# Output projection and feed-forward product in three float32r passes, residuals in place, new step tables

## The chip, the cores and the metric

One Trainium2 chip, all 8 of its cores. Each core runs the same program on its own 4 of the 32 sequences (256 of 2048 tokens); nothing is exchanged. The metric is the device time in microseconds of the slowest core; shorter is better.

## What is computed

Two gated layers in a row, each an attention part and a feed-forward part, all in float32, with a layer norm before each part:

```python
x = x + tanh(g_xattn[0]) * L0_xattn(layernorm(x), ctx, ctx)   # 16 heads, 4 superposed maps, then out @ Wo.T + bo
x = x + tanh(g_ffn[0])   * L0_ffn(layernorm(x))               # x @ W.T + bias + 8 low-rank adapters
x = x + tanh(g_xattn[1]) * L1_xattn(layernorm(x), ctx, ctx)   # linear attention, softmax over features and over keys
x = x + tanh(g_ffn[1])   * L1_ffn(layernorm(x))               # x @ W_up.T + one of 4 experts per token
```

x is 32 x 64 x 512. The change touches `out @ Wo.T` of the first line and the whole product of the second, both 256 x 512 by 512 x 512 on a core.

## The kernel before, in words

A core's 256 tokens are two pairs of sequences, a pair being 128 partitions. Everything fits in SBUF at once; each weight is loaded once. There are no loops to speak of: the program is a list of named steps, and five tables at the head of the file (TENSOR, VECTOR, SCALAR, GPSIMD, LOADS, L51 to L75) say in which order each engine takes them. A step has a kind and numbers (the pair, or sequence and half). The same name on two engines is one step's two sides: TensorE fills a PSUM region (3 wide ones of two banks, 2 narrow ones of one), the other engine empties it. `place_tiles` gives regions by the order of TENSOR. Every engine works through its table in order, so a step that waits holds all that is behind it.

Kinds that the prediction speaks of:

- k1 (step kw): the first key weight, split on ScalarE and VectorE; kl: logits of the second layer's keys, followed by a maximum (VectorE), an exponential (ScalarE) and a transposition kt; k, q, v: first layer projections; km, qm: keys and queries in high and low parts.
- sm: scores for their maximum; VectorE reduces them (L590), copies the 32 values to `max_twice` (L598), TensorE transposes that (mt, L1040), VectorE makes `max_t` of it (L608); ss: the scores proper; w, wt: weighting by values.
- at, o: transposition of the attention output and the output projection (`project`, L945: four float32 matmuls of 128x512); ft, f: the same for the feed-forward product; lf: adapters added into its weight `wf_t`. n, i, b: layer norm on VectorE, reciprocal root on GpSimd, bias into the residual on GpSimd.
- xh, xl: high and low part of the normed x for the second layer (`x_split`, L637 on VectorE, L423 on GpSimd); ql, qs, qp, qt: its query logits, shift by maximum, division by the denominator on GpSimd (L479), transposition; y: attention output; sq, yn, rt: its norm (L663 to L665), spread and multiplied in; uw: high and low part of the last weight (`wu_hi` on ScalarE, `wu_lo` on GpSimd, L471), then z, u, ux: routing and the last product.

The product u is made of three float32r products already, as is kl of two. A float32r high part is a rounding copy on ScalarE, the low part a subtraction:

```python
            def rest_of(out, whole, high):

                return nc.gpsimd.tensor_tensor(out, whole, high.bitcast(F32), ALU.subtract)
```

Of the kernel before, what the change touches and what calls it, by code (L numbers as in the profile page):

```python
# [51 lines left out]
kl00 kl01 kt00 kl10 kt01 kl11 kt10 kl20 kt11 k kl21 kt20 kc0 kl30 kl31 xt0 xt1 kt21 q1 kt31 q0 kt30 km kc1 qm v1 v0  # L52
sm00 sm01 vm0 mt00 ss00 sm10 vm1 mt01 sm11 mt10 ss01 ss10 mt11 w0 ss11 sm20 lf0 w1 mt20 wt0 sm21 wt1 sm30 lf1 at0 mt21
o0 ss20 ss21 mt30 sm31 ft0 w2 mt31 f0 ss30 ss31 w3 wt2 wt3 ql00 ql01 at1 qs00 o1 ql10 qs01 qt00 ft1 ql11 qs10 f1 qs11
vo qt01 g0 g1 qt10 ql20 qt11 ql21 qs20 ql30 qs21 ql31 y00 qs30 qt20 qs31 y01 qt21 sq0 qt30 qt31 rt0 y10 y11 ut0 sq1 z0
# [3 lines left out]
kw kl00 id sx1 kl01 kt00 kl10 n01 kl11 kl20 sx0 bi n00 kl21 mx k kl30 xt0 kl31 km qm sm00 mt00 sm01 sm10 mt01 mt10  # L59
sm11 mt11 sm20 w0 lf0 mt20 wt0 wt1 sm21 mt21 lf1 sm30 o0 n10 mt30 sm31 w2 mt31 f0 n20 xl0 wt2 wt3 ql00 ql01 qs00 o1  # L60
n11 ql10 qs01 ql11 qs10 f1 qs11 n21 g0 xl2 g1 ql20 ql21 qs20 ql30 ql31 qs21 qs30 qs31 yn0 rt0 n30 yn1 z0 rt1 n31 ux00
ux01 z1 ux10 ux11
""".split()
SCALAR = """
th ch0 kw ch1 kl00 kl01 ch2 kl10 kt01 kl11 kt10 ch3 kl20 kt11 kl21 kt20 kc0 xt1 kl30 kl31 q1 kt21 kt31 kt30 q0 km kc1
qm v1 v0 ss00 lu vm0 ss01 ss10 ss11 vm1 w1 at0 qw ss20 ss21 ft0 ss30 ss31 xh0 xh1 w3 at1 qs00 qs01 ft1 qt00 qs10 uw
qs11 vo qt01 xh2 xh3 qt10 qt11 qs20 qs21 y00 qs30 qs31 qt20 y01 qt21 sq0 qt30 qt31 y10 y11 ut0 sq1 uh0 zt0 ut1 uh1 zt1
""".split()
GPSIMD = """
cl0 cl1 i01 cl2 i00 b01 b00 cl3 vx qw b10 i10 i20 xl1 qp00 i11 b11 qp01 qp10 i21 qp11 xl3 qp20 qp21 qp30 qp31 uw i30  # L70
ul0 i31 ul1
""".split()
LOADS = """
c0 scalars k1 wo1 c1 x1 const gate c_t x0 wk part q1 biases la wq lora_up wv wo wv1 lb0 wf wu
# [116 lines left out]
def build(nc, t):  # L191
    with ExitStack() as ctx:
# [5 lines left out]


# [37 lines left out]
        x, xn = sb("x", [P, PAIRS, D]), sb("xn", [P, PAIRS, D])  # L237
        x3 = x
# [680 lines left out]
        def _(pe):  # L919
# [177 lines left out]
            for step in TENSOR:  # L1097
# [60 lines left out]
                if k == "o":  # L1158
                    wait_loaded("wo")
                    wait_read(pe, f"at{n}")  # L1160
                    done = project(tile[:], attn_t[:, pair].rearrange("p (k n) -> p k n", k=KC), wo_t)
# [133 lines left out]
```

## Time and profile before

| | us |
|---|---|
| three runs: median (lowest to highest) | 168.93 (168.44 to 168.99) |
| the profiled execution, own time | 169.12 |
| its span, first to last instruction of the slowest core | 167.3 |
| spans of the 8 cores | 164.8 to 167.3 |
| TensorE busy, share of the span | 147.8, 88% |
| VectorE, ScalarE, GpSimd busy | 102.3, 79.8, 47.6 |

The span is that of the slowest core (core 0); 1.82 us of the execution's time lie around it. A matmul's busy time is modelled and overlaps its neighbours, so the chain of waits is read for what TensorE costs, and the busy table only for where it is idle. Two levels of TensorE's clock occur, 2.4 GHz (granted clock 1.00) and 1.2 GHz; a mean between them is a stretch with both.

### The profile page before, as it was taken

Reading aid. Unit: us, or ns where it says so; the run is one execution under the profiler, and the core shown is the slowest. Engines: PE = TensorE matmul, PEld = TensorE weight load, DVE = VectorE, ACT = ScalarE, POOL = GpSimd, SP = SyncE. Lnnn points to the kernel's source line nnn. Section 1 sums busy time; section 2 is a strip of 40 time slices with the busy share of each in tenths; the row PEclk is TensorE's granted clock in tenths of the full one; section 3 lists DMA queues with packets and bytes.
Section 4 is the critical chain, followed back from the end, with each engine's and each line's share of the span. In section 5 each row is a group of like instructions: output and inputs, shape, how many; then the busy total and the mean of one; then the engine's idle time right before and its main releaser. Section 6 shows DMA issues by size and latency. Waiting matters only on the chain.

```text
span 167.3 us, 3044 instructions; the slowest of 8 cores (164.8 to 167.3 us)
## 1 busy us (share of the span) xinstructions
PE 147.8 (88%) x1170; PEld 109.1 (65%) x1170; DVE 102.3 (61%) x171; ACT 79.8 (48%) x132; POOL 47.6 (28%) x54
## 2 busy tenths in 40 slices
PE   7369799999999999999799968999799980999993
PEld 6148588488856888868366655566576670569792
DVE  0186580960008997549887359598978919606622
ACT  3435970356499934561214171267834793042300
POOL 3523059200000000000205040368733698023320
PEclk9956999999999999999999999999999999579968
DMA  4799200999100000510000050000000000000001
GB/s 83 194 280 302 95 4 0 312 283 316 47 4 0 0 0 6 178 76 0 4 0 0 4 215 35 0 4 2 0 4 0 0 2 0 4 2 0 31 31 63
DMA packets 4206, 10.80 MB, mean 65 GB/s; under 512 B 1216, under 2 KB 1984, under 8 KB 3424
## 3 DMA queue, kind: packets, MB, share of 16 engines
q1 hardware_dynamic: 4192, 10.61, 20.7%
q8 instruction: 9, 0.15, 0.4%
q14 instruction: 5, 0.04, 0.1%
HBM read 10.08 MB, written 0.52 MB: 63 GB/s over the span
## 4 chain that ended last, share of the span: by engine, by line
PE 71%; DVE 13%; ACT 6%; issue 4%; DMA 3%; SPq 0%; POOL 0%; ACTq 0%; DVEq 0%
PE ps_narrow L947 8%; PE ps_narrow L933 8%; PE ps_wide L926 7%; PE ps_narrow L1088 6%; PE ps_narrow L983 4%; PE ps_wide L941 4%; PE ps_wide L1203 3%; PE ps_wide L1026 3%; DVE attn L622 3%; DMA k<-in_k_dram 3%; PE ps_wide L1070 2%; PE ps_narrow L1002 2%; DVE rnorm L663 2%; PE ps_narrow L926 2%; PE ps_wide L955 2%
## 5 line engine op out<-in xcount | busy, mean ns | idle before, releaser
L479 POOL TENSOR_TENSOR q_exp<-q_exp,q_rden 128x1024 f32<-128x1024 f32 x8 | 15.3, 1920 | 15.7 <-DVE q_rden L657 15.7
L818 ACT ACTIVATE ke<-ps_wide,neg_max_k 128x512 f32<-128x512 f32 x16 | 10.8, 687 | 12.2 <-DVE neg_max_k L568 12.2
L847 ACT ACTIVATE probs<-ps_wide 128x1024 f32<-128x1024 f32 x8 | 8.0, 1025 | 17.3 <-PE ps_wide L1033 17.3
L423 POOL TENSOR_TENSOR q_l<-q,q_h 128x512 fp32r<-128x512 f32 x1 | 1.3, 1271 | 52.0 <-issue 52.0
L568 DVE TENSOR_REDUCE neg_max_k<-ps_wide 128x2 f32<-128x1024 f32 x8 | 9.8, 1219 | 9.8 <-PE ps_wide L966 9.8
L560 DVE SCALAR_TENSOR_TENSOR kz_lo<-ps_wide,const,kz_hi 64x512 fp32r<-64x512 f32 x8 | 5.7, 747 | 12.7 <-ACT kz_hi L809 12.6
L926 PE MATMUL ps_wide<-const,ke 128*128 128x128 f32 x64 | 9.5, 298 | 2.4 <-ACT ke L818 2.4
L856 ACT ACTIVATE q_exp<-ps_wide 128x1024 f32<-128x1024 f32 x8 | 8.2, 1026 | 6.8 <-PE ps_wide L1070 6.8
L590 DVE TENSOR_REDUCE neg_max<-ps_wide 128x16 f32<-128x1024 f32 x8 | 9.8, 1220 | 2.6 <-PE ps_wide L1013 2.5
L926 PEld LDWEIGHTS ps_wide<-const,ke 128*128 128x128 f32 x64 | 8.3, 156 | 4.6 <-issue 2.2
L654 DVE TENSOR_REDUCE q_den<-q_exp 128x16 f32<-128x1024 f32 x8 | 9.7, 1209 | 1.2 <-ACT q_exp L856 1.2
L965 PE MATMUL ps_wide<-c_split,k_h 128*128 128x512 f32 x16 | 7.8, 485 | 2.6 <-DVE k_l L705 2.6
L1088 PE MATMUL ps_narrow<-q_t,g_t 128*64 128x256 f32 x64 | 10.1, 477 | 0.0
L648 DVE TENSOR_REDUCE q_max<-ps_wide 128x16 fp32r<-128x1024 f32 x8 | 9.5, 1203 | 1.0 <-PE ps_wide L1062 0.9
L793 ACT ACTIVATE q_t<-ps_wide 128x1024 f32<-128x1024 f32 x8 | 8.1, 1024 | 3.2 <-PE ps_wide L926 2.4
L926 PE MATMUL ps_wide<-const,q_exp 128*128 128x128 f32 x64 | 8.5, 276 | 1.0 <-POOL q_exp L479 0.9
L793 ACT ACTIVATE ke_t<-ps_wide 128x1024 f32<-128x1024 f32 x7 | 7.1, 1028 | 4.3 <-PE ps_wide L926 2.5
L663 DVE TENSOR_SCALAR rnorm<-rnorm 128x8 f32<-128x8 f32 x2 | 4.1, 2050 | 8.1 <-ACT rnorm L909 8.1
L926 PEld LDWEIGHTS ps_wide<-const,q_exp 128*128 128x128 f32 x64 | 7.0, 142 | 2.5 <-issue 2.3
L442 POOL TENSOR_TENSOR rstd<-mv,eps 128x1 f32<-128x1 f32 x8 | 1.7, 207 | 24.5 <-DVE mv L490 15.2
L1061 PE MATMUL ps_wide<-q_h,x_split 128*128 128x512 f32 x16 | 7.1, 445 | 1.5 <-issue 1.5
L1088 PEld LDWEIGHTS ps_narrow<-q_t,g_t 128*64 128x64 f32 x64 | 5.4, 173 | 4.3 <-issue 3.3
(156 smaller groups left out, 363.5 us busy)
## 6 DMA issues: line engine op xcount, KB each, us to landing
wk_t<-in_wk_dram SPq DMA_DIRECT2D x1, 1024.0 KB, 10.3
wq_t<-in_wq_dram SPq DMA_DIRECT2D x1, 1024.0 KB, 6.2
wv_t<-in_wv_dram SPq DMA_DIRECT2D x1, 1024.0 KB, 8.8
wo_t<-in_wo_dram SPq DMA_DIRECT2D x1, 1024.0 KB, 11.4
wf_t<-in_wf_dram SPq DMA_DIRECT2D x1, 1024.0 KB, 4.8
wu_t<-in_wu_dram SPq DMA_DIRECT2D x1, 1024.0 KB, 4.7
biases<-in_biases_dram SPq DMA_DIRECT2D x1, 514.0 KB, 10.2
c<-in_c_dram SPq DMA_DIRECT2D x2, 256.0 KB, 4.1
```

The lines of the kernel that those rows point to most:

```text
L479: signal(nc.gpsimd.tensor_tensor(*queries_and_denominators(buffer), ALU.mult), q_prob_ready[buffer])
L568: nc.vector.tensor_reduce(neg_max_k[:, b, 2 * u:2 * u + 2], region(step)[:], AX.X, ALU.max, negate=True).then_inc(kmax_ready, 1)
L590: own.link(nc.vector.tensor_reduce(neg_max[:, b, u], region(step)[:].rearrange("p a (x k) -> p (a x) k", k=S), AX.X, ALU.max, negate=True))
L648: nc.vector.tensor_reduce(q_max[:, buffer], region(step)[:].rearrange("p n (h d) -> p (n h) d", d=DH), AX.X, ALU.max, negate=True).then_in ...
L654: own.link(nc.vector.tensor_reduce(q_den[:, buffer], by_head(q_exp[buffer][:]), AX.X, ALU.add))
L793: empty(step, nc.scalar.activation(dst, src, ACT.Copy))
L818: exp = nc.scalar.activation(ke[:, u, jj], region(step)[:, jj], ACT.Exp, bias=neg_max_k[:, b, 2 * u + jj:2 * u + jj + 1], accum_out=den_k[ ...
L856: empty(tile_of(step), nc.scalar.activation(q_exp[buffer][:], flat(region(tile_of(step))[:]), ACT.Exp))
L926: mm = nc.tensor.transpose(tile[:, columns(j)], src(j), ident)
L933: mm = nc.tensor.matmul(tile[:, columns(n, TOK)], w[:, k, columns(2 * int(number(step)) + n)], rhs[:, k, :], start=k == 0, stop=k == KC - 1)
L947: mm = nc.tensor.matmul(tile, lhs[:, k, :], rhs[:, k, :], start=k == 0, stop=k == KC - 1)
L1088: mm = nc.tensor.matmul(tile[columns(b, S), 0:D // 2], g_t[:, pair, b, j, :], q_t[:, b, j, columns(side, D // 2)], start=j == 0, stop=j == ...
```

## The change

It replaces the float32 product of `project` by three float32r products (high by high, high by low, low by high: 12 matmuls in place of 4). The weight Wo is split once (`oh` on ScalarE, `ol` on GpSimd, 128x2048), the feed-forward weight in two halves (`fh`, `fl`) after the adapters are in it. The transposed activations, which ScalarE copied out of PSUM, are now copied there as high parts and read a second time by VectorE, which subtracts. To fit in SBUF, low parts take the place of what they are made from, and x1, x2 become x itself. The step tables and the order of loads are new.

```diff
 LOADS = """
-c0 scalars k1 wo1 c1 x1 const gate c_t x0 wk part q1 biases la wq lora_up wv wo wv1 lb0 wf wu
+c0 k1 scalars c1 lora_up gate x1 const part x0 c_t wv1 wk biases q1 lb0 wq wv la wo wf wu wo1
 """.split()
...
-        x3 = x
+        x1 = x2 = x3 = x
...
+                if k == "ol":
+                    pool.wait_ge(wo_hi_ready, 1)
+                    pool.wait_ge(loaded["wo"], 16)
+                    signal(rest_of(flat(wo_l[:]), flat(wo_t[:]), flat(wo_h[:])), wo_lo_ready)
+                if k == "fl":
+                    wait_read(pool, f"lf{n[0]}")
+                    pool.wait_ge(wf_hi_ready[n[0]], 1)
+                    some = columns(n[0], 2)
+                    signal(rest_of(flat(wf_l[:, some]), flat(wf_t[:, some]), flat(wf_h[:, some])), wf_lo_ready)
...
+            def low_of(step, low, high, hi_ready):
+
+                pair = int(number(step))
+                wait_full(dve, step)
+                dve.wait_ge(hi_ready[pair], 1)
+                empty(step, nc.vector.tensor_tensor(low, region(step)[:], high.bitcast(F32), ALU.subtract))
...
+                if k == "at":
+                    wait_full(act, step)
+                    nc.scalar.activation(attn_h[:, n[0]], region(step)[:], ACT.Copy).then_inc(attn_hi_ready[n[0]], 1)
...
+                if k == "oh":
+                    act.wait_ge(loaded["wo"], 16)
+                    wait_full(act, "km")
+                    wait_full(act, "qm")
+                    nc.scalar.activation(flat(wo_h[:]), flat(wo_t[:]), ACT.Copy).then_inc(wo_hi_ready, 1)
+                if k == "fh":
+                    wait_read(act, f"lf{n[0]}")
+                    some = columns(n[0], 2)
+                    nc.scalar.activation(flat(wf_h[:, some]), flat(wf_t[:, some]), ACT.Copy).then_inc(wf_hi_ready[n[0]], 1)
...
-            def project(tile, lhs, rhs):
+            def project(tile, high, low, w_high, w_low):
+
                 for k in range(KC):
-                    mm = nc.tensor.matmul(tile, lhs[:, k, :], rhs[:, k, :], start=k == 0, stop=k == KC - 1)
+                    nc.tensor.matmul(tile, high[:, k, :], w_high[:, k, :], start=k == 0, stop=False)
+                    nc.tensor.matmul(tile, high[:, k, :], w_low[:, k, :], start=False, stop=False)
+                for k in range(KC):
+                    mm = nc.tensor.matmul(tile, low[:, k, :], w_high[:, k, :], start=False, stop=k == KC - 1)
                 return mm
...
                 if k == "o":
-                    wait_loaded("wo")
+                    pe.wait_ge(wo_lo_ready, 1)
                     wait_read(pe, f"at{n}")
...
                 if k == "f":
                     wait_read(pe, f"ft{n}")
-                    wait_read(pe, "lf0")
-                    wait_read(pe, "lf1")
+                    pe.wait_ge(wf_lo_ready, 2)
```

The tables move steps at three places that matter here. **GpSimd, second half of the program**, where it divides the query exponentials and splits the last weight. Before (L479 is qp, the second L423 is uw):

```order
L479 TENSOR_TENSOR q_exp<-q_exp,q_rden 128x1024
L423 TENSOR_TENSOR x_split<-xn,x_split 64x512
L479 TENSOR_TENSOR q_exp<-q_exp,q_rden 128x1024 x4
L423 TENSOR_TENSOR wu_lo<-wu_t,wu_hi 128x2048
L442 TENSOR_TENSOR rstd<-mv,eps 128x1
L443 TENSOR_TENSOR rstd<-rstd,minus_half 128x1
```

and in the change (L501 is qp, L436 the subtraction):

```order
L501 TENSOR_TENSOR q_exp<-q_exp,q_rden 128x1024
L436 TENSOR_TENSOR wu_lo<-wu_t,wu_hi 128x2048
L436 TENSOR_TENSOR x_split<-xn,x_split 64x512
L501 TENSOR_TENSOR q_exp<-q_exp,q_rden 128x1024 x4
L455 TENSOR_TENSOR rstd<-mv,eps 128x1
L456 TENSOR_TENSOR rstd<-rstd,minus_half 128x1
```

The weight's low part moved from behind the last division to ahead of the fourth sequence's x_split and four divisions.

**GpSimd, from the end of the key stage to the first x_split**, where before there stood only q1's low part and the small steps. In the change:

```order
L436 TENSOR_TENSOR wo_l<-wo_t,wo_h 128x2048
L476 TENSOR_TENSOR x<-x,biases 128x512
L436 TENSOR_TENSOR wf_l<-wf_t,wf_h 128x1024
L455 TENSOR_TENSOR rstd<-mv,eps 128x1
L456 TENSOR_TENSOR rstd<-rstd,minus_half 128x1
L461 TENSOR_TENSOR gate_r<-rstd,tanh_g 128x1
L436 TENSOR_TENSOR wf_l<-wf_t,wf_h 128x1024
L436 TENSOR_TENSOR q_l<-q,q_h 128x512
L476 TENSOR_TENSOR x<-x,biases 128x512 x2
```

Three subtractions are new; the biases of pair 0 and 1 moved here from the start of the program, and the second half of wf_l stands behind the first layer norm's three small steps.

**VectorE around the first output projection.** Before (L598 ends an sm, L608 is mt, L774 lf1, L631 o0):

```order
L598 COPY max_twice<-neg_max 128x2x16
L608 TENSOR_TENSOR max_t<-ps_wide,const 128x256
L774 TENSOR_TENSOR wf_t<-wf_t,ps_wide 128x1024
L590 TENSOR_REDUCE neg_max<-ps_wide 128x16
L598 COPY max_twice<-neg_max 128x2x16
L631 SCALAR_TENSOR_TENSOR x<-ps_narrow,tanh_g,x 128x512
```

and in the change:

```order
L627 COPY max_twice<-neg_max 128x2x16
L602 TENSOR_TENSOR attn_l<-ps_narrow,attn_h 128x512
L619 TENSOR_REDUCE neg_max<-ps_wide 128x16
L627 COPY max_twice<-neg_max 128x2x16
L807 TENSOR_TENSOR wf_t<-wf_t,ps_wide 128x1024
L637 TENSOR_TENSOR max_t<-ps_wide,const 128x256
L660 SCALAR_TENSOR_TENSOR x<-ps_narrow,tanh_g,x 128x512
```

The low part of the attention output is new there, and the adapter addition and max_t moved behind the next reduction.

## Rows read from the trace of the kernel before

**Rows 1.** Windows: stretch, length, busy PE, PEld, DVE, ACT, POOL, clock, DMA.

```profile
107.90:121.70 13.80, 12.22 (x122) 8.73 (x121) 12.78 (x20) 10.19 (x11) 10.56 (x11) 1.00 0.01 2
...
136.70:150.00 13.30, 8.53 (x47) 5.24 (x48) 7.43 (x10) 3.96 (x7) 5.89 (x5) 0.74 0.01 2
```

**Rows 2.** Timeline around 137 us: start, duration, engine, line, form.

```profile
137.15 4.50 POOL L423 TENSOR_TENSOR wu_lo<-wu_t,wu_hi 128x2048 fp32r<-128x2048 f32 x1
...
137.76 3.93 DVE L663 TENSOR_SCALAR rnorm<-rnorm 128x8 f32<-128x8 f32 x1 [3.46 <-ACT rnorm L909]
...
142.53 1.08 PE L926 MATMUL ps_narrow<-const,attn_t 128*128 128x128 f32 x4 [4.13 <-DVE attn_t L665]
```

**Rows 3.** Chain that ended last, pieces of y (L1088).

```profile
127.64 1.88 PE ps_narrow L1088 x16
...
143.62 6.13 PE ps_narrow L1088 x32
```

**Rows 4.** Chain that ended last, the start, and one float32r matmul of 128x512.

```profile
1.64 4.33 DMA k<-in_k_dram
...
21.41 6.94 PE ps_wide L941 x32
...
28.34 0.23 PE ps_wide L965
```

**Rows 5.** Timeline of the first 33 us, VectorE.

```profile
22.11 0.49 DVE L522 TENSOR_SCALAR biases<-biases,tanh_g 128x512 f32<-128x512 f32 x1
...
32.04 1.22 DVE L536 TENSOR_TENSOR k_raw<-ps_wide,part 128x1024 f32<-128x1024 f32 x1
```

**Rows 6.** Groups by line: busy and mean ns, idle before.

```profile
L897 ACT ACTIVATE wu_hi<-wu_t 128x2048 fp32r<-128x2048 f32 x1 | 1.9, 1910 | 0.0
...
L583 DVE TENSOR_TENSOR g_t<-ps_wide,rden_k 128x512 f32<-128x512 f32 x2 | 1.4, 691 | 0.1
...
L423 POOL TENSOR_TENSOR wu_lo<-wu_t,wu_hi 128x2048 fp32r<-128x2048 f32 x1 | 4.5, 4503 | 0.0
```

**Rows 7.** Timeline of the score stage.

```profile
60.56 0.84 ACT L828 ACTIVATE v_raw<-ps_narrow,part 128x256 f32<-128x256 f32 x2 [1.45 <-PE ps_narrow L933]
...
65.64 0.18 DVE L598 COPY max_twice<-neg_max 128x32 f32<-128x32 f32 x1
...
67.66 0.33 PE L1040 MATMUL ps_wide<-const,max_twice 128*128 128x128 f32 x1
```

**Rows 8.** Chain that ended last, around the first output projection.

```profile
80.61 1.24 DVE neg_max L590
...
82.50 3.49 PE ps_narrow L947 x8
```

**Rows 9.** Timeline from the first output projection to the feed-forward product.

```profile
87.60 0.18 DVE L490 BATCH_NORM_AGGREGATE mv<-stats 128x2 f32<-128x6 f32 x1
...
90.87 3.67 PE L947 MATMUL ps_narrow<-wf_t,xn_t 128*128 128x512 f32 x8
```

**Rows 10.** Timeline: the low parts of x_split and the query logits that need them.

```profile
98.45 0.69 DVE L637 TENSOR_TENSOR x_split<-xn,x_split 64x512 fp32r<-64x512 f32 x1 [0.70 <-ACT x_split L801]
...
119.03 2.05 POOL L479 TENSOR_TENSOR q_exp<-q_exp,q_rden 128x1024 f32<-128x1024 f32 x1 [0.62 <-DVE q_rden L657]
...
120.19 1.44 DVE L637 TENSOR_TENSOR x_split<-xn,x_split 64x512 fp32r<-64x512 f32 x1
...
121.23 1.55 POOL L423 TENSOR_TENSOR x_split<-xn,x_split 64x512 fp32r<-64x512 f32 x1
...
121.73 0.47 PE L1061 MATMUL ps_wide<-q_h,x_split 128*128 128x512 f32 x1 [1.46 <-issue]
...
124.97 0.50 PE L1061 MATMUL ps_wide<-q_h,x_split 128*128 128x512 f32 x1
```

**Rows 11.** Groups by line of the query stage.

```profile
L654 DVE TENSOR_REDUCE q_den<-q_exp 128x16 f32<-128x1024 f32 x8 | 9.7, 1209 | 1.2 <-ACT q_exp L856 1.2
...
L909 ACT ACT_TABLE_LOAD x1 | 1.3, 1283 | 0.0
```

More of the change, by code:

```diff
@@ L51 @@
 TENSOR = """
[L52 to L55, printed above, removed]
+kl00 kl01 kt00 kl10 kt01 kl11 kt10 kl20 kt11 k kt20 kl21 kc0 xt0 kt21 kl30 xt1 kl31 q1 kt30 q0 kt31 km qm kc1 v0 v1
+sm00 vm0 sm01 mt00 sm10 ss00 vm1 mt01 mt10 sm11 ss01 ss10 mt11 w0 ss11 sm20 lf0 w1 mt20 wt0 wt1 sm21 lf1 at0 sm30 mt21
+o0 ss20 ss21 mt30 sm31 ft0 w2 mt31 f0 ss30 ss31 w3 wt2 wt3 ql00 ql01 at1 ql10 qs00 o1 qs01 ql11 qs10 qt00 ft1 f1 qs11
+vo g1 g0 qt01 qt10 ql20 qt11 ql21 qs20 qs21 ql30 ql31 y00 qs30 qt20 qs31 y01 qt21 qt30 sq0 qt31 rt0 y10 y11 ut0 sq1 z0
 rt1 u0 zt0 ux00 ut1 ux01 z1 u1 zt1 ux10 ux11
@@ L58 @@
 VECTOR = """
[L59 to L62, printed above, removed]
+kw kl00 kl01 kt00 kl10 sx0 kl11 sx1 mx kl20 id k n01 n00 bi kl21 xt0 kl30 kl31 km qm sm00 mt00 sm01 sm10 mt01 mt10
+sm11 mt11 sm20 w0 lf0 mt20 wt0 wt1 sm21 at0 sm30 lf1 mt21 o0 n10 mt30 sm31 ft0 w2 mt31 f0 n20 xl0 wt2 wt3 ql00 at1
+ql01 qs00 ql10 o1 n11 qs01 ft1 qs10 ql11 f1 qs11 n21 g1 xl2 g0 ql20 ql21 qs20 ql30 qs21 ql31 qs30 qs31 yn0 rt0 n30 yn1
+z0 rt1 n31 ux00 ux01 z1 ux10 ux11
 """.split()
 SCALAR = """
[L65 to L67 removed]
+ch0 ch1 kw ch2 kl00 kl01 th kl10 kt01 kl11 kt10 kl20 kt11 ch3 kl21 kt20 kc0 xt1 kl30 kt21 kl31 kt30 q1 q0 kt31 km kc1
+qm v0 v1 oh vm0 ss00 lu ss01 ss10 ss11 vm1 w1 fh0 qw at0 fh1 ss20 ss21 ft0 ss30 ss31 xh0 xh1 w3 at1 qs00 qs01 uw ft1
+qs10 qs11 qt00 vo xh2 xh3 qt01 qt10 qt11 qs20 qs21 y00 qs30 qs31 qt20 y01 qt21 sq0 qt30 qt31 y10 y11 ut0 sq1 uh0 zt0
+ut1 uh1 zt1
 """.split()
 GPSIMD = """
[L70 to L71 removed]
+vx cl0 cl2 cl1 cl3 i01 i00 ol b00 fl0 i10 fl1 qw b10 b01 i20 xl1 qp00 i11 qp01 b11 qp10 i21 qp11 uw xl3 qp20 qp21 qp30
+qp31 i30 ul0 i31 ul1
 """.split()
 LOADS = """
[L74 removed]
+c0 k1 scalars c1 lora_up gate x1 const part x0 c_t wv1 wk biases q1 lb0 wq wv la wo wf wu wo1
 """.split()
@@ L197, in sb, with in_one_place @@
             return scope.enter_context(nc.sbuf_tensor(name, shape, dt))
+        def in_one_place(first, then):
+            with ExitStack() as before:
+                one = sb(*first, scope=before)
+            return one, sb(*then)
         ps = {f"wide{n}": ctx.enter_context(nc.psum_tensor(f"ps_wide{n}", [P, 2, D], F32)) for n in range(WIDE_REGIONS)}
@@ L1158, in _ @@
                 if k == "o":
[L1159 removed]
+                    pe.wait_ge(wo_lo_ready, 1)
                     wait_read(pe, f"at{n}")
[L1161 removed]
+                    done = project(tile[:], *(part[:, pair].rearrange("p (k n) -> p k n", k=KC) for part in (attn_h, attn_l)), wo_h, wo_l)
                 if k in ("ft", "ut"):
```

42 lines of the change are left out of this document (28 added, 14 removed).

## The prediction

> **What bounds the kernel now.** I read the busy table and the windows first: TensorE is what the program waits for, busy for 12.22 of 13.80 us in the query stage, but for only 8.53 of 13.30 us late in the program, and there its mean clock is 0.74 [rows 1]. The timeline shows why. VectorE's floor on the norm, 8 values a partition, lasts 3.93 us, from 137.76 to 141.69; GpSimd's low part of the last weight, `wu_lo`, runs from 137.15 to 141.65 [rows 2]. Both end together, so the small operation was held until the large one was over. TensorE idled 4.13 us for it, and the reader should see in the chain what came after: 32 records of L1088 took 6.13 us, where 16 took 1.88 at full clock, so 3.76 would have done [rows 3]. That one collision costs some 6 us, more than the float32 products that the change is about.
>
> **The products.** A projection holds the chain for 3.49 us [rows 8]. A float32r matmul of the same 128x512 takes 0.23 [rows 4]; twelve are 2.8. That is 0.65 us less, four times: 2.6 us of TensorE. What is added: 1.91 us of ScalarE for each of two weights' high parts, 4.50 of GpSimd for each low part [rows 6] (Wf's in two halves), and four subtractions from PSUM on VectorE of 128x512, by the nearest row of that size and kind 0.69 each [rows 6]. The ScalarE copies of the activations were there before.
>
> Does the saving reach the end? VectorE's chain ends the wait there, not TensorE: its reduction runs from 80.61 to 81.85 and the first projection starts at 82.50 [rows 8]. With `attn_l` after the reduction and its small copy, it starts at about 82.85 and ends at 85.65, 0.3 early. For f0, `wf_l`'s second half stands behind the small steps of a layer norm whose statistics were ready at 87.78 [rows 9]; three such steps are about 0.9, the half is 2.25, so f0 may start at 90.95, against 90.87 before [rows 9]. A small copy of VectorE (sm31) is ready at about 89.9 and, if held like the norm's, goes at 90.95; the feed-forward low part after it puts f0 at 91.9, its end at 94.7, 0.2 late. For pair 1, at1 adds 0.7 in a VectorE queue that is full, and ft1's low part stands behind a query reduction and denominators; f1 starts some 0.5 late and ends 0.15 early. On f's end hangs all that follows (residual, norm, x_split, logits). So of 2.6 us I count **0.0** as kept. Ends: -2.6 (all kept), +1.5 (two more queue places late by 0.7).
>
> **The long subtraction of Wo.** ScalarE finishes v at 61.40 [rows 7]; `oh` takes 1.91, so `ol` runs on GpSimd from 63.3 to 67.8, in time for o0. But this is the stage in which VectorE's 32-value copies from SBUF to SBUF feed the transpositions. One stood at 65.64, used at 67.66 [rows 7]. Now it comes at about 66.2 and, held like the norm's operation of 8 values [rows 2], ends at 68.0; the next reduction (1.24) and copy come after, so mt10 is at 69.6, and ss01, which needs the one before and its max_t, runs nearly 2 us late; as sm11 has moved up in the gap, sm20 is late by 1.45. What waits behind: TensorE's whole queue, then w0, wt and VectorE's chain above. I take **+1.45**; without the hold the new order costs 0.15, and at most the copy waits 2.2. The trace shows no copy of this form against a long GpSimd operation, only the norm's; it is nearest.
>
> The Trainium skill, SBUF — State Buffer, section "SBUF: two separate sides", says that VectorE in a two-port mode and GpSimd take an exclusive lock, the one that starts first holding it for its whole instruction, and names the fp32 copy from SBUF to SBUF as such a mode. By that rule the copy waits and the sum stands; if the copy were no such case, the sum would be 1.3 lower. The norm's rows agree with the rule to 0.05 us.
>
> **The start.** k1's load is issued at 1.64 and lands 4.33 later [rows 4], behind the scalars and in front of wo1's small packets. It is now issued 0.5 earlier and wo1 is last. I take kl00 1.0 us earlier; the reductions and exponentials behind it then move as a chain to k, which took 6.94 from 21.41 [rows 4]. There the new order gives back: VectorE takes k_raw (1.22), two normalisations and four bias operations ahead of kl21's maximum [rows 5]; with 0.49 as the price of each of the four big ones, kt21 is ready 0.75 after TensorE wants it. **-0.25**, between 0 and -2.3 (if TensorE's clock, low in part of that chain, stays up, another 2). Loads: wk comes behind some 0.2 MB more, which I count at nothing, as k needs it only near 20 us; wf and wu wait on the same steps as before; wo1, now behind wu, is needed some 20 us later. x in place, the biases' move and q1's are free: GpSimd is idle there. Their cover gone, a bias costs 1.3.
>
> **The end.** `wu_lo` now runs right after the division that ends at 121.08 [rows 10]: from 121.1 to 125.6. The x_split behind it, 1.55 at 121.23 before [rows 10], ends at 127.1, and ql30, at 124.97 before [rows 10], goes at 127.2: 2.2 late. This is half filled, since qs21 has moved ahead of it. From there: two logits, y00, qs30, then exponential, denominators (1.21 and 0.25 [rows 11]) and a division of 1.9 on GpSimd twice; the last division ends at 137.7, where it ended at 137.15 [rows 2]. After it GpSimd has nothing. The table load (1.28 [rows 11]) ends near 138.0, the norm's small operations are not held, and rt0 starts at 139.2 instead of 142.53 [rows 2]: **-3.3**, that is 3.76 of held time less 0.45 given back. TensorE then idles about a us at a time rather than 4.13, and the two y of pair 1 take 3.8 instead of 6.13 [rows 3]: **-2.3**. Ends: -6.5 (all of it and a faster u1), 0 (below).
>
> **Sum.** -0.25 + 1.45 + 0.0 - 3.3 - 2.3 = -4.4, from 169.12 (span 167.3 and 1.82 around it): 164.7. The profiled execution is 0.2 above the median, so 164.5 against 168.93.
>
> **Rivals.**
> - *The clock falls all the same* before y10: from 135 on TensorE has transpositions and tiny matmuls only. For: before, it fell in such a stretch. Against: that stretch had 4.13 us of idle, and the one from 115.8 to 121.7, as thin and with 1.46 of idle [rows 10], kept a clock of 1.00 [rows 1]. Then 2.3 are lost: 166.8. Chance 0.22.
> - *The small copies aren't held*: 1.3 less, 163.2. Only the norm's row speaks to it. Chance 0.12.
> - *The early clock stays up*, as idle ahead of kl00 shrinks: 2.2 less, 162.3. Chance 0.10.
> - *Slower: `wu_lo` takes the port ahead of pair 1's first x_split on VectorE.* Before, that operation (0.69 unhindered) lasted 1.44, having waited from 120.19 for the division that ended at 121.08 [rows 10]. It is ready 0.9 ahead of that end now; if it comes later than the end, it waits for 4.50 instead: ql20 goes from 121.7 to 126.2, ql30 3.2 later than in my forecast, and after 5.9 us of idle TensorE runs the next stretch at half clock, 2.3 as in rows 3. 164.5 + 3.2 + 2.3 = 170.0. It decides at 0.9 us of delay between two queues. Chance 0.08.
> - *The hold only changes its partner*: the last division, not `wu_lo`, meets the norm, and the late ql30 eats the rest; 168.8. Chance 0.04.
>
> **Numbers.** My case has 0.44, the rest as given. About 0.3% is what a measurement here can tell from no change. Faster by more: 0.44 + 0.22 + 0.12 + 0.10 = 0.88; within: 0.04; slower: 0.08. The range runs from 161.9 (the early clock, with a little of the products kept) to 168.0 (the clock's fall, with 1.2 us of the products' upper end). Time 164.5.
>
> **What would show it.** The norm's floor at some 0.2 us and TensorE's idle ahead of rt0 at about one; y10 and y11 at 3.8 together; projections of 2.8; `ol` beside one max_twice copy of some 1.8 us; `wu_lo` from 121 on, with x_split (L436) right behind and TensorE idle about a us before ql30; kl00 near 6.5. Wrong would be: a small VectorE operation of 2 us or more where I have none, f0 or f1 ending over 1 us from before's place, or a clock of 1.2 GHz after 127.

## The result and the profile after

The changed kernel takes 165.91 us (165.71 to 165.97, 4 runs); the kernel before, on the same chip, 168.96 (168.44 to 169.09, 4 runs). The ratio of the two is 0.9823 (0.9801 to 0.9845). The forecast was 164.5 in a range of 161.9 to 168.0.

The profiled execution took 165.94 us; its slowest core is core 3 with a span of 164.2 us, and the others lie between 161.4 and 164.2. TensorE is busy for 142.0 us (147.8 before), VectorE 102.4, ScalarE 83.9, GpSimd 56.7.

The timeline of core 3 late in the program, VectorE and then TensorE; the columns are start, duration, engine, line, operation, and in brackets the idle time ahead and who ended it:

```profile
142.16 0.17 DVE L692 TENSOR_SCALAR rnorm<-rnorm 128x8 f32<-128x8 f32 x1 [3.40 <-ACT rnorm L958]
...
143.17 0.63 PE L975 MATMUL ps_narrow<-const,y_sq 128*128 128x128 f32 x4 [0.73 <-DVE y_sq L694]
144.10 3.67 PE L1141 MATMUL ps_narrow<-q_t,g_t 128*64 128x256 f32 x32 [0.30 <-ACT q_t L826]
```

This answers to [rows 2, 3]: the floor on the norm takes 0.17 us and not 3.93, TensorE idles 0.73 us ahead of rt0 and not 4.13, and y10 and y11 take 3.67 and not 6.13. GpSimd's `wu_lo` lies 20 us earlier, ahead of its x_split:

```profile
121.54 2.05 POOL L501 TENSOR_TENSOR q_exp<-q_exp,q_rden 128x1024 f32<-128x1024 f32 x1 [0.62 <-DVE q_rden L686]
123.55 5.01 POOL L436 TENSOR_TENSOR wu_lo<-wu_t,wu_hi 128x2048 fp32r<-128x2048 f32 x1
128.71 1.26 POOL L436 TENSOR_TENSOR x_split<-xn,x_split 64x512 fp32r<-64x512 f32 x1
```

The other end of the forecast, the long subtraction of Wo beside the copies that feed the transpositions (GpSimd, then VectorE, then TensorE, around 65 us):

```profile
62.11 4.58 POOL L436 TENSOR_TENSOR wo_l<-wo_t,wo_h 128x2048 fp32r<-128x2048 f32 x1 [34.97 <-ACT wo_h L906]
...
64.88 1.85 DVE L627 COPY max_twice<-neg_max 128x32 f32<-128x32 f32 x1
...
68.22 0.30 PE L1093 MATMUL ps_wide<-const,max_twice 128*128 128x128 f32 x1 [1.05 <-DVE max_twice L627]
```

The copy took 0.18 before [rows 7]. It starts while `wo_l` runs and ends with it (66.73 and 66.69). A second copy, at 90.69, lasts 1.05 beside `wf_l`.

Two rows that nobody forecast. The windows of the stretch from o1 to the end of f1, core 3 and core 0 of the same execution; the columns are window, length, busy time (and instructions) of PE, PEld, DVE, ACT and POOL, granted clock, DMA:

```profile
105.70:118.30 12.60, 10.90 (x45) 8.54 (x46) 10.14 (x14) 5.35 (x5) 7.89 (x7) 0.86 0.01 2
...
105.90:117.00 11.10, 9.39 (x45) 7.45 (x46) 10.18 (x14) 5.39 (x5) 6.80 (x7) 1.00 0.01 2
```

On core 3 the clock fell to 1.2 GHz inside f1, which took 4.57 us; on core 0 it stayed at 2.4 GHz and f1 took 3.0. Two of the 8 cores had this fall, and one of them is the slowest core; TensorE idled 1.59 us ahead of f1 on all eight. And on core 0 ahead of the second pair's query logits:

```profile
120.14 1.16 PE L1045 MATMUL ps_wide<-vo_t,kc 64*64 64x64 f32 x64 [1.85 <-ACT vo_t L830]
121.23 1.96 PE L975 MATMUL ps_wide<-const,q_exp 128*128 128x128 f32 x16
123.82 0.50 PE L1114 MATMUL ps_wide<-q_h,x_split 128*128 128x512 f32 x1 [0.63 <-DVE g_t L612]
```

ql20 starts 6.86 us behind the end of f1; before it was 5.9 (115.8 to 121.73).

In some executions, whatever the kernel, some of the cores show a lower clock for long stretches and the time is some per cent longer, so every time and ratio below is that of the others, of which e1 has one, the kernel before two on e1's chip, and c0 and e3 three each. To compare kernels that ran on different chips, and cores whose loads landed at different times, the program is cut at five points that every trace shows. The table has, for each stretch, the median over the 8 cores of the profiled execution (in e1, c0 and e10 one with such cores, two to four of the eight; A to D are hardly touched by them), worked out from the timeline's rows; where the clock did not fall, the cores of a kernel agree within 0.1 us in A, B, C and D (e1's B within 0.2; e16 is told below).

| kernel | first product with max_twice, at | A: to the end of f1 | B: to the end of the last division | C: to y10 | D: y10 and y11 | E: to the end |
|---|---|---|---|---|---|---|
| before | 64.3 | 52.2 | 21.4 | 6.4 | 5.9 | 16.2 |
| changed | 62.9 | 53.9 | 22.9 | 2.9 | 3.7 | 16.1 |
| e1_early_wu_lo | 63.9 | 52.2 | 25.0 | 2.9 | 3.7 | 16.1 |
| e2_late_wu_lo | 62.9 | 53.9 | 22.8 | 6.3 | 5.9 | 16.1 |
| e3_float32_products | 63.2 | 53.0 | 23.0 | 2.9 | 3.7 | 16.8 |
| e4_copy_by_reduce | 63.2 | 52.1 | 22.9 | 2.9 | 3.7 | 18.8 |
| c0_changed_again | 62.9 | 53.9 | 22.9 | 2.9 | 3.7 | 16.8 |
| e5_vo_before_qt00 | 64.1 | 53.9 | 22.9 | 2.9 | 3.7 | 16.1 |
| e8_qt01_before_g | 63.5 | 53.9 | 23.0 | 2.9 | 3.7 | 16.2 |
| e10_loads_as_before | 64.4 | 53.9 | 22.9 | 2.9 | 3.7 | 16.1 |
| e12_query_stage_as_before | 62.9 | 53.9 | 21.4 | 2.5 | 3.7 | 17.7 |
| e13_both | 63.0 | 52.1 | 21.4 | 2.5 | 3.7 | 17.6 |
| e16_both_and_ft1 | 63.0 | 53.6 | 21.4 | 2.5 | 3.7 | 17.6 |
| e15_wu_lo_behind_xl3 | 63.6 | 52.2 | 21.4 | 2.5 | 3.7 | 16.1 |

A of e16 has the clock's fall inside f1 on five of the cores; without it, it is 52.0. A and B are where the change loses (1.7 and 1.5 us), the start, C and D where it gains (1.4, 3.5 and 2.2). Two columns are less sure than the others, as the clock decides them core by core: the start (the same loads and the same early steps give 62.9 in c0 and 64.1 in e5) and E (16.1 and 16.8 for one and the same kernel, changed and c0).

### The profile page after: what moved, and what is told of

Same layout as the page of the kernel before. It is cut to its first block, busy times and chain, and to the rows that moved or that the text cites. A ratio compares the mean times of both kernels' runs of the same rounds, so it can differ in the third digit from the quotient of the medians.

```text
span 164.2 us, 3092 instructions; the slowest of 8 cores (161.4 to 164.2 us)
## 1 busy us (share of the span) xinstructions
PE 142.0 (86%) x1186; PEld 110.1 (67%) x1186; DVE 102.4 (62%) x175; ACT 83.9 (51%) x135; POOL 56.7 (35%) x57
## 4 chain that ended last, share of the span: by engine, by line
PE 66%; DVE 16%; ACT 7%; issue 7%; DMA 2%; POOL 0%; ACTq 0%; DVEq 0%
PE ps_narrow L982 9%; PE ps_wide L975 6%; PE ps_narrow L1141 5%; PE ps_narrow L1036 4%; PE ps_wide L990 4%; PE ps_narrow L997 3%; DVE neg_max L619 3%; DVE attn L651 3%; PE ps_narrow L998 3%; PE ps_narrow L1000 3%; PE ps_wide L1079 3%; PE ps_narrow L975 3%; PE ps_wide L1255 2%; PE ps_wide L1008 2%; PE ps_wide L1018 2%
## 5 line engine op out<-in xcount | busy, mean ns | idle before, releaser
L501 POOL TENSOR_TENSOR q_exp<-q_exp,q_rden 128x1024 f32<-128x1024 f32 x8 | 15.3, 1921 | 12.1 <-DVE q_rden L686 12.1
L436 POOL TENSOR_TENSOR wo_l<-wo_t,wo_h 128x2048 fp32r<-128x2048 f32 x1 | 4.6, 4579 | 35.0 <-ACT wo_h L906 35.0
L436 POOL TENSOR_TENSOR c_split<-c,c_split 64x512 fp32r<-64x512 f32 x4 | 5.1, 1266 | 15.8 <-ACT c_split L834 15.5
L436 POOL TENSOR_TENSOR wf_l<-wf_t,wf_h 128x1024 fp32r<-128x1024 f32 x2 | 4.7, 2354 | 10.9 <-ACT wf_h L910 10.9
L1141 PE MATMUL ps_narrow<-q_t,g_t 128*64 128x256 f32 x64 | 7.6, 383 | 0.3 <-ACT q_t L826 0.3
L982 PE MATMUL ps_narrow<-xn_t,wq_t 128*128 128x256 f32 x32 | 7.3, 381 | 0.0
```

Of the source, the lines that this page charges most:

```text
L501: signal(nc.gpsimd.tensor_tensor(*queries_and_denominators(buffer), ALU.mult), q_prob_ready[buffer])
L982: mm = nc.tensor.matmul(tile[:, columns(n, TOK)], w[:, k, columns(2 * int(number(step)) + n)], rhs[:, k, :], start=k == 0, stop=k == KC - 1)
L1141: mm = nc.tensor.matmul(tile[columns(b, S), 0:D // 2], g_t[:, pair, b, j, :], q_t[:, b, j, columns(side, D // 2)], start=j == 0, stop=j == ...
```

## The experiments

Chips differ, so times are read beside those of the kernel before on the same chip: e1 to e4 ran on one (before: 170.0), c0, e5, e8 and e10 on a second (170.2), e12, e13, e15 and e16 on a third (169.8). Differences are read from the stretches above first.

### Is it the one move?

**e1_early_wu_lo**: the kernel before, and nothing but this.

```diff
-... qp11 xl3 qp20 qp21 qp30 qp31 uw i30
+... qp11 uw xl3 qp20 qp21 qp30 qp31 i30
```

> The kernel before, with one step moved: GpSimd's low part of the last weight (wu_lo) right after the fourth division instead of behind the last one, as the change has it; nothing else of the change. Theory (the gain is the collision at the norm): the floor on the norm falls from 3.93 us to about 0.2, TensorE's idle ahead of rt0 from 4.13 to about 1 us, y10 and y11 take about 3.7 instead of 6.13; rt0 comes some 2 to 3 us earlier, and the time is 163 to 165 us, 4 to 6 below the kernel before. If so, most or all of the change's gain is this one move, and the products and the rest give nothing or cost. Rival (the gain is spread over products, order and start): this kernel gains at most 1.5 us, 167.5 or more.

167.51 us in a single run, where the kernel before has 169.97 and 170.05: 2.5 gained, which neither the theory (4 to 6) nor the rival (at most 1.5) had. The hold is gone (the floor takes 0.17 us, C is 2.9, D 3.7), but rt0 and y10 come no earlier than before: what C and D give, 5.7 us, B takes back by 3.6. The timeline of TensorE and GpSimd, core 3, tells why:

```profile
125.97 1.26 POOL L423 TENSOR_TENSOR x_split<-xn,x_split 64x512 fp32r<-64x512 f32 x1
...
127.33 0.47 PE L1061 MATMUL ps_wide<-q_h,x_split 128*128 128x512 f32 x1 [2.42 <-issue]
127.64 0.46 PE L1062 MATMUL ps_wide<-q_l,x_split 128*128 128x512 f32 x1
127.90 0.63 PE L1061 MATMUL ps_wide<-q_h,x_split 128*128 128x512 f32 x1
128.33 0.63 PE L1062 MATMUL ps_wide<-q_l,x_split 128*128 128x512 f32 x1
```

ql30 waits 2.42 us for the x_split that stands behind `wu_lo`, and matmuls of 128x512 then come 0.43 us apart (127.90 and 128.33) instead of 0.23: the clock fell to 1.2 GHz, on all six cores whose clock was otherwise undisturbed (the other two, cores 0 and 1, were at 0.81 from 88 on). So one edit both makes the gain and loses more than half of it.

**e2_late_wu_lo**: the changed kernel with `uw` behind qp31 again.

> The changed kernel with that one step moved back: wu_lo behind the last division again, all else as changed. Theory: the collision with the norm's small operations returns (floor of about 4 us), TensorE idles some 4 us ahead of rt0 and runs y10 and y11 at half clock; the time is 168 to 171 us, 2 to 5 above the changed kernel and within 1.5 of the kernel before. The x_split of pair 1 and ql30 come up to 2 us earlier, which is lost at the norm. Rival (products and order carry the gain): 166 to 167, still under the kernel before by 2 or more.

172.9 us, ratio to the kernel before 1.016 (1.011 to 1.022): slower than it, and by 2.9 us where the expectation allowed 1.5. C and D are back at before's 6.4 and 5.9, and the floor is held again (core 3):

```profile
141.94 3.56 DVE L692 TENSOR_SCALAR rnorm<-rnorm 128x8 f32<-128x8 f32 x1 [3.40 <-ACT rnorm L958]
```

B is 22.8 where the changed kernel has 22.9: `wu_lo` ahead of xl3 costs the changed kernel 0.1 us, not 3.6. Without the move the rest of the change loses.

**e15_wu_lo_behind_xl3**: the kernel before with `uw` one place later than in e1.

```diff
-... qp11 xl3 qp20 qp21 qp30 qp31 uw i30
+... qp11 xl3 uw qp20 qp21 qp30 qp31 i30
```

> The kernel before, with wu_lo behind the x_split of GpSimd (xl3) and ahead of the fifth division, where in the experiment e1_early_wu_lo it stood ahead of xl3. Nothing else of the change. Theory (the collision at the norm is what the change gains on, and e1 lost half of it since ql30 waited for wu_lo and xl3): the stretch from f1's end to y01 stays at before's 15.7 us, where e1's was 19.6; the last division ends within 0.5 us of before's, y10 starts 2.9 behind it where before it was 6.4, y10 and y11 take 3.7 for 6.1. Together 5.5 to 6.3 less than before: 163 to 163.6 where the kernel before takes 169. Rival A (wu_lo holds the fifth division, which ends a wu_lo late): the last division 2 us or more late, 165.5. Rival B (the clock falls somewhere else, as in e1 after y01's wait): 1.5 to 2.5 us more than the theory says.

162.85 us (162.29 to 163.98) for 169.84: ratio 0.961 (0.956 to 0.966), as the theory had it and the best of all, with no float32r product in the projections and none of the other moves. GpSimd's timeline on core 0, then VectorE and TensorE at the norm:

```profile
121.28 1.55 POOL L423 TENSOR_TENSOR x_split<-xn,x_split 64x512 fp32r<-64x512 f32 x1
122.90 4.59 POOL L423 TENSOR_TENSOR wu_lo<-wu_t,wu_hi 128x2048 fp32r<-128x2048 f32 x1
128.00 1.90 POOL L479 TENSOR_TENSOR q_exp<-q_exp,q_rden 128x1024 f32<-128x1024 f32 x1 [0.50 <-DVE q_rden L657]
...
137.75 0.17 DVE L663 TENSOR_SCALAR rnorm<-rnorm 128x8 f32<-128x8 f32 x1 [3.45 <-ACT rnorm L909]
...
139.79 3.67 PE L1088 MATMUL ps_narrow<-q_t,g_t 128*64 128x256 f32 x32 [0.40 <-ACT q_t L793]
```

GpSimd was idle there: `wu_lo` fits between the x_split and the next division, which waits 0.50 us for its denominators as if nothing had happened. A and B are before's to the tenth, C and D fall by 3.8 and 2.2. The measured gain of 7.0 is 1.0 more than that sum; where the rest is was not followed.

### What the products are worth, and the hold

**e3_float32_products**: the changed kernel's order with single float32 products.

```diff
-project(tile[:], *(part[:, pair]... for part in (attn_h, attn_l)), wo_h, wo_l)
+project(tile[:], y_sq[:, pair]..., wo_t)
```

with `oh`, `ol`, `fh`, `fl` and VectorE's at and ft gone from the tables.

> The changed kernel with its two projections as single float32 products again (no high and low parts of wo, wf and of their activations; ScalarE copies the transposed activations as before), the new step order, the in-place residuals and the early wu_lo kept. Theory (the prediction's term of 0.0 for the products, and a hold of 1.45 us by wo_l): the projections take 3.5 instead of 3.0 us, but no copy of max_twice is held, so sm20's reduction comes 1 to 1.8 us earlier; f1 starts earlier, with less idle ahead of it; the time is 0.5 to 2 us below the changed kernel, 164 to 165.4. Rival (the products are worth their 4 times 0.5 us): 1 to 2 us above it, 167 to 168.

167.01 us, ratio 0.981 (0.975 to 0.988) to the kernel before; the changed kernel, on other chips, has 0.982, so the times do not tell the two apart, and the 164 to 165.4 expected missed. A is 0.9 us shorter than the changed kernel's, E longer, as four cores were at 0.81 there. The expectation that no copy is held missed too: one still was, beside GpSimd's small subtraction q_l and a bias step that the new order puts there:

```profile
L627 DVE COPY max_twice<-neg_max x8: 180/182/1189, 61.7 to 89.4; 128x32 f32<-128x32 f32 x8
```

(shortest, median and longest in ns). That is core 2.

**e4_copy_by_reduce**: the changed kernel with the copy as a reduction over an axis of length 1.

```diff
-nc.vector.tensor_copy(max_twice[...], neg_max[:, b, u].unsqueeze(1).to_broadcast([P, 2, 16]))
+nc.vector.tensor_reduce(max_twice[...], neg_max[:, b, u].unsqueeze(1).unsqueeze(3).to_broadcast([P, 2, 16, 1]), AX.X, ALU.max)
```

> The changed kernel with the 32-value copy into max_twice on VectorE written as a maximum over an axis of length 1 (the same values out of the same input, another instruction). Theory (the copy is held until GpSimd's long subtraction ends, because it is a copy from SBUF to SBUF): the reduction is not held, it lasts under 0.3 us at 64.9 and at 90.7 where the copies lasted 1.85 and 1.05, TensorE's waits on max_twice (2.5 us in all) shrink to some 0.5, and the time is 1 to 2 us below the changed kernel, 163.9 to 164.9. Rival A (any small VectorE operation out of SBUF is held beside GpSimd): the same durations, the same time. Rival B (the copies were not on the path): the durations fall, the time stays within 0.3.

The instructions that touch `max_twice`, core 0:

```profile
L627 DVE TENSOR_REDUCE max_twice<-neg_max x8: 185/186/186, 62.3 to 89.9; 128x32 f32<-128x32 f32 x8
...
  issue: 1.0, 3
  DVE max_twice L627: 0.5, 2
```

and beside it the same GpSimd subtraction as ever:

```profile
62.60 4.59 POOL L436 TENSOR_TENSOR wo_l<-wo_t,wo_h 128x2048 fp32r<-128x2048 f32 x1 [35.27 <-ACT wo_h L906]
...
65.36 0.19 DVE L627 TENSOR_REDUCE max_twice<-neg_max 128x32 f32<-128x32 f32 x1
66.71 0.19 DVE L627 TENSOR_REDUCE max_twice<-neg_max 128x32 f32<-128x32 f32 x1
```

Nothing is held, TensorE's waits on it fall from 2.5 to 0.5 us, and A falls by 1.8, from 53.9 to 52.1: o0 starts 1.2 us earlier, and the stretch from its end to f0 is 0.6 shorter. It is the form of the instruction that decides. The Trainium skill, SBUF — State Buffer, section "Who interferes with whom", says just this: a copy and a tensor_scalar can take the port pair that GpSimd uses, and a tensor_reduce on trn2 never does; by that rule, these rows agree. The run's time does not show it (167.40 us, ratio 0.986, 0.978 to 0.994; 163.9 to 164.9 was expected), as in the last stretch the clock was low on six cores (E 18.8).

With the hold gone, A of the whole change (52.1) is that of the kernel before (52.2). And e3, less the us that its own held copy costs, comes to 52.0 as well; that whole us is on the path, for e3's f0 starts 5.9 us behind the end of o0 and before's 4.9. The first projection shows the exchange by itself: counted from the first product with max_twice, o0 starts at 19.25 in e4 and at 18.60 in e3, and ends at 22.25 and 22.26. The products net nothing.

### The stretch from f1 to the last division

**e5_vo_before_qt00** and **e8_qt01_before_g** each undo one pair of moves, **c0_changed_again** is the changed kernel beside them.

```diff
-qs10 qs11 qt00 vo xh2 xh3 qt01      (SCALAR, e5)
+qs10 qs11 vo qt00 xh2 xh3 qt01
-vo g1 g0 qt01 qt10 ql20             (TENSOR, e8)
+vo qt01 g1 g0 qt10 ql20
```

> The changed kernel itself, as it is, on the same chip as the three below. The stretches of cores that stayed at full clock should repeat: from the end of f1 to the start of y01 17.6 us, from the first product with max_twice to the end of f1 53.9, from the last division to y10 2.9, y10 and y11 3.7.

166.24 us (165.68 to 167.42); A, B, C, D and the 17.6 repeat. E does not: it is 17.4 to 21.4 on four cores, where the clock was at 0.81, on one of them also at 0.50.

> The changed kernel with ScalarE's copy of vo ahead of its copy of qt00, as before the change. TensorE waited 1.85 us for vo_t ahead of g1. Theory A (that wait is what made the stretch from f1's end to y01 1.9 us longer than before): TensorE reaches g1 about a us earlier, the stretch falls from 17.6 to 16.6, the time by 1.0. Theory B (ql20 waits for the second reduced g, behind x_split on VectorE, since it takes the PSUM region of g0): vo_t comes a us earlier and TensorE waits less ahead of g1, but x_split and the second g end where they did, as x_split is held by the fourth division; ql20 moves by 0.3 at most and the time stays within 0.3.

165.77 us (164.71 to 166.06), within c0's scatter; B 22.9, the stretch from f1's end to y01 17.6. TensorE, core 0:

```profile
120.68 1.52 PE L1045 MATMUL ps_wide<-vo_t,kc 64*64 64x64 f32 x64 [0.94 <-ACT vo_t L830]
...
125.28 0.50 PE L1114 MATMUL ps_wide<-q_h,x_split 128*128 128x512 f32 x1 [1.19 <-DVE g_t L612]
```

The wait for vo_t is 0.9 us shorter, the one for g_t, ahead of ql20, 0.6 longer, and ql20 stays 6.87 us behind the end of f1. Theory A, which was also my first reading of the trace, falls: the longest wait of the stretch was not the one that set it.

> The changed kernel with TensorE's step qt01 ahead of g1 and g0, as before the change. The PSUM regions are handed out in TensorE's order, so ql20 then takes the region of g1, which VectorE reads first, ahead of x_split, and not that of g0, which it reads behind it. Theory B: ql20 starts 0.9 to 1.0 us earlier against f1's end (from 6.8 us behind it to 5.9), the stretch from f1's end to y01 falls from 17.6 to 16.7, and the time by 0.9. Theory A (vo_t's wait is the cost): TensorE's wait ahead of g1 is only filled with qt01, ql20 stays, and so does the time.

168.68 us (167.66 to 168.91), slower than c0; ql20 at 6.8 us behind f1's end on six cores. Theory B missed too, in part: the region is free now, but the step ahead of ql20 waits. TensorE and ScalarE, core 0:

```profile
122.60 1.09 PE L975 MATMUL ps_wide<-const,q_exp 128*128 128x128 f32 x8 [1.62 <-ACT q_t L826]
123.45 0.48 PE L1114 MATMUL ps_wide<-q_h,x_split 128*128 128x512 f32 x1
...
120.22 1.28 ACT L834 ACTIVATE x_split<-xn 64x512 fp32r<-64x512 f32 x2 [0.54 <-DVE xn L524]
121.53 1.02 ACT L826 ACTIVATE q_t<-ps_wide 128x1024 f32<-128x1024 f32 x1
```

qt10 fills the region of qt01, and ScalarE copies qt01 out only behind its x_split. The new wait of 1.62 us is longer than those it replaces (0.63 and part of 1.85), and on the two slowest cores the clock fell behind it.

**e12_query_stage_as_before** undoes all of it together, on four engines:

```diff
-vo g1 g0 qt01 qt10 ... qs20 qs21 ql30 ... qt30 sq0   +vo qt01 g0 g1 qt10 ... qs20 ql30 qs21 ... sq0 qt30   (TENSOR)
-n21 g1 xl2 g0 ... ql30 qs21 ql31           +n21 g0 xl2 g1 ... ql30 ql31 qs21          (VECTOR)
-qs11 qt00 vo xh2 xh3 qt01                  +qs11 vo qt00 qt01 xh2 xh3                 (SCALAR)
-qp11 uw xl3 qp20                           +qp11 xl3 uw qp20                          (GPSIMD)
```

> The changed kernel with the steps between f1 and rt0 in the order of before on TensorE and VectorE, ScalarE's vo, qt00 and qt01 ahead of its x_split, and GpSimd's xl3 ahead of wu_lo (the order of qt00 is the change's). Theory (the stretch from f1's end to y01 is 1.9 us longer since ql20 waits for a late reader of its region or for qt01's copy, and ql30 for qs21's maximum and for wu_lo, each of which hides the others): the stretch falls from 17.6 to between 15.7 and 16.3 us, with ql20 5.9 to 6.1 us behind f1's end, and the time by 1.3 to 1.9. Rival (something of the earlier stages is late for it): it stays over 17 and the time within 0.3.

ql20 is 5.95 us behind f1's end, the stretch to y01 15.6, B is before's 21.4, C 2.5: 1.9 us in all, the upper end of the expectation. The time, 165.97 for 169.84 before (0.979, 0.974 to 0.983), shows almost nothing of it, against the 1.3 to 1.9 expected. It is lost behind y11: E is 17.7 instead of 16.1, as the clock fell there on five cores.

**e13_both** is e12 with e4's reduction, **e16_both_and_ft1** that with VectorE's ft1 ahead of qs01.

> The kernel e12_query_stage_as_before with the copy into max_twice as the maximum over an axis of length 1, as in e4_copy_by_reduce. Both edits act in different stages, so their gains should add up: 1.8 us between the first product with max_twice and the end of f1 (52.1 for 53.9), and 1.3 to 1.9 behind it; together 3.1 to 3.7 below the changed kernel, 162.2 to 162.8 where the changed kernel takes 165.9. If the clock falls at f1 or at the query stage, now that TensorE reaches its waits earlier, 1.5 less of it is seen.

164.44 us, ratio 0.971 (0.966 to 0.976), where 162.2 to 162.8 was expected, or 1.5 more with a fall of the clock. A 52.1 and B 21.4, so the stretches add up; E is 17.6 again, the clock falling on seven cores. Its windows from the end of y11, core 0:

```profile
142.64:151.50 8.86, 8.49 (x64) 7.35 (x63) 5.66 (x17) 3.52 (x8) 2.60 (x6) 1.00 0.04 15
151.50:155.00 3.50, 3.50 (x20) 3.50 (x20) 1.01 (x5) 0.00 (x0) 1.25 (x1) 0.58 0.11 37
```

and those of e15, core 0, where the same work keeps its clock:

```profile
143.47:152.40 8.93, 8.56 (x64) 7.41 (x64) 5.66 (x17) 3.52 (x8) 2.69 (x6) 1.00 0.04 15
152.40:155.80 3.40, 3.40 (x30) 3.27 (x29) 1.01 (x5) 0.27 (x1) 1.17 (x1) 1.00 0.12 39
```

What differs ahead of that point I can't name: TensorE is busy for 8.5 of 8.9 us in both, and the same fall is on one core of the changed kernel and on one of e15.

> The kernel e13_both with VectorE's low part ft1 ahead of the reduction for qs01 (it stands behind it in the change). TensorE idled 1.6 us ahead of f1. Theory (f1 waits for ft1's place in VectorE's queue): from the start of o1 to f1 falls from 8.05 to 7.2 us or less, the idle ahead of f1 below a us, and the time by 0.5 to 0.9 against e13_both. Rival (n11's norm or the product for qs01 sets it): f1 moves by under 0.3, and qs01 comes later by 0.7.

164.67 us; from o1 to f1 still 8.05. The rival holds, and the move has a price: qs01's denominators are late, GpSimd's second division starts at 113.45 and not at 111.14 (core 0 of e16 and of e13), and on the three cores where f1 kept its clock ql20 comes 7.5 us behind f1's end for 5.95 and B is 22.9; on the other five f1's longer run hides it. VectorE, core 0:

```profile
109.19 0.51 DVE L521 TENSOR_SCALAR xn<-x,mv 128x512 f32<-128x512 f32 x1
111.27 0.69 DVE L602 TENSOR_TENSOR xn_l<-ps_narrow,xn_h 128x512 fp32r<-128x512 f32 x1 [1.57 <-ACT xn_h L901]
```

From the norm it is a chain: transposition, ScalarE's high part, then the subtraction that needs it. This last 0.69 us is new on the path and is as long as what the product saves, 0.65. With o0's exchange above, that is why the products net nothing. It is so in this kernel's order of waits: the steps o and f wait for VectorE's subtraction ahead of their first product, though eight of the twelve need only high parts of the activation. A version that starts these eight earlier was not tried.

### The start

**e10_loads_as_before**: the changed kernel with the old order of loads.

> The changed kernel with the order of the loads of before the change. Theory (the start's gain comes from k1 first and wo1's small packets last): kl00 starts 0.6 to 0.8 us later than in the changed kernel, and the first product with max_twice 0.8 to 1.4 later; the time rises by 0.8 to 1.4. Rival (the gain is in the new order of VectorE's and TensorE's steps between kl and q1): kl00 comes later but the first product with max_twice by less than 0.3.

167.60 us (166.77 to 169.03) with 166.24 for c0. kl00 starts at 7.5 (median) instead of 6.7, and the first product with max_twice is at 64.4, as before the change, and not at 62.9. The first of these repeats in every trace: 7.5 to 7.7 with the old order of loads (before, e1, e15, e10), 6.7 to 6.8 with the new. The second scatters, as the clock falls for some us on some cores between 6 and 16 us: e5, with the new loads, has 64.1. From kl00 to that product it takes 56.1 us (median of 24 cores) with the old order of steps and 56.2 (80 cores) with the new, and the product comes 0.7 us earlier over the same cores. So the order of the loads gives 0.8 us, the new order of the steps there nothing, and what the table shows beyond that lies within this scatter.

## Why the prediction came out as it did

The direction stood, and so did the mechanism of the main term, the hold at the norm; the gain was 3.05 us and not 4.4, and the forecast 1.4 us too fast. Step by step, for the slowest cores (core 0 before, core 3 after; the parts add up to -3.1):

- **The end.** rt0 was to come 3.3 us earlier: B and C together give 1.95 (1.5 lost, 3.5 won). The held time did go (C), and y10 and y11 gave 2.5 for the 2.3 forecast. The term that was mis-sized is the 0.45 given back: it is 1.5. I let ql30 be late by `wu_lo` and counted nothing for the other moves there. Those alone cost 1.4 in B: it is 22.8 in e2, which has them and `wu_lo` late, and 21.4 before and in e12, where they are undone. ql20 takes a region that is read late, or waits for a copy that is, and qs21 stands ahead of ql30 with a wait for a maximum. The time of `wu_lo` was hidden behind them (22.9 for e2's 22.8: 0.1).
- **The long subtraction of Wo.** A copy of 1.85 us, forecast some 1.8. By e4 the first hold made o0 1.2 us late, where the sum had 1.45 with the new order's part, and the second cost 0.6, which was to vanish in the products' term. Right in mechanism, and near in size.
- **The products.** 0.0 kept, of 2.6. Without holds A is within 0.1 us of before's. This stood; the reason given, VectorE's queue, was half of it, as e16 shows that for f1 the new serial step counts and not its place in the queue. e4 and e3 show the exchange for o0; f0 and o1 were not looked at by themselves.
- **The start.** Forecast -0.25, measured -0.7, between these two cores as over all traces (-1.4 between the medians of the two executions). The give-back of kt21's 0.75 us, which the sum took off, did not occur: TensorE has no wait ahead of it. The loads give 0.8 (e10).
- **The clock.** Named as a risk ahead of y10, it held there in every profiled execution that had `wu_lo` early, two cores of e1 apart that were at 0.81 from 88 us on. It fell inside f1 instead, at 1.5 us on the slowest core. Before, TensorE had been busy for 10.72 of 10.80 us of that stretch; now for 9.4 of 11.1, with 1.6 idle ahead of f1. On core 0 the same 1.6 us cost no fall. Over all profiled executions it fell there on 19 of 80 cores of kernels with the three products and on none of 32 with the float32 ones. The sum had no term for it. In the tail the slowest core before took 17.6 us and the slowest after 16.4, with medians of 16.2 and 16.1: these 1.2 us are of the core, not of the change.
- **Luck.** The misses partly cancel: 1.35 in the end and 1.75 in A (1.5 of it the clock) against 1.15 in the tail, 0.45 at the start and 0.2 in y. Without the tail's 1.2 us the forecast would have been some 2.5 us too fast.
- **Its own signs.** Of those that it named as wrong, two occurred: f1 ended 1.2 us behind before's place on core 0 (116.96 for 115.79) and 2.5 on core 3, and core 1 was at 1.2 GHz from about 150 to 153. Of those that should show it, TensorE's idle of a us ahead of ql30 was not there; it idled 0.89 ahead of qs21, for a maximum.
- **The rivals.** The slower one, `wu_lo` in front of an x_split that delays TensorE until its clock falls, did not happen in the changed kernel, but e1 is nearly that case: GpSimd's x_split instead of VectorE's, 2.4 us of idle, and a fall of the clock. The small copies were held, against the second rival. The early clock did not stay up in general: it was low on two cores.

What stays open: why E keeps its clock on seven of eight cores in the changed kernel and in e15 and loses it on five and seven in e12 and e13, so that 3.7 us won in A, B and C are only half seen in e13's time. A version with e15's move and the new order of the loads, which these runs point to (by the start's repeated part some 0.8 us under e15), was not tried.

## What to carry to other kernels

When a large change gains, look for the one move in it that does: here one word in one table is worth more by itself (0.961) than the whole change (0.982), and the rest of the change loses time (e2). Move a long GpSimd operation into a stretch in which GpSimd would only wait for its next input, and not merely away from where it hurts; one place in the table was 3.6 us. And where a faster product waits for one more serial operation on each activation, it must save more than that operation takes, or be ordered so that only the part that needs it waits.

## What was not expected of the hardware

- A reduction over an axis of length 1 does what a copy does in the same time (0.186 us for 0.181) and isn't held beside the GpSimd operation beside which the copy lasted 1.85.
- On two of the chips a third level occurred. The last stretch of core 2 of e3_float32_products, and two us within it, which show that it is a level and no mean of the other two:

```profile
146.00:163.10 17.10, 14.34 (x91) 12.29 (x89) 7.69 (x24) 3.29 (x8) 3.64 (x5) 0.81 0.09 31
...
150.00:152.00 2.00, 2.00 (x18) 2.00 (x16) 1.90 (x6) 0.27 (x1) 0.00 (x0) 0.81 0.00 0
```

The Trainium skill, TensorE: Matmul & The Clock Gate, section "Seeing it yourself", names a state at 13/16 of the clock that takes the whole die once three of its cores run dense matmuls. The row's 0.81 agrees with that figure. That it takes the whole die these traces do not bear out: in this execution it is on cores 2 and 3 and on 4 and 5, one pair of neighbours of each die, from 146 us on, and cores 0, 1, 6 and 7 are never at it; in c0, e1 and e10 it comes in such pairs too, in e4 on both pairs of one die and one of the other. What brought it on no run here shows.
